# Attention stage: rounding and splitting q and k of both heads at once from the PSUM bank, with transfers that put the halves in place

**Profiler page.** The page is one execution under the profiler, slowest core; times in us unless marked ns, Lnnn a source line. Parts: engine busy times, 40 slices in busy tenths (PEclk is TensorE's granted clock), DMA queues, the critical chain, the costliest instruction groups (busy, mean ns, idle before and its releaser), DMA issues. The chain is left out here.

```text
span 3430.2 us, 57717 instructions
## 1 busy us (share of the span) xinstructions
PE 3026.6 (88%) x13750; PEld 2186.3 (64%) x13750; DVE 2580.7 (75%) x4834; ACT 1922.4 (56%) x3650; POOL 2145.3 (63%) x2647
## 2 busy tenths in 40 slices
PE   6999999999679989989999989989999999688297
PEld 4677677776446666666666666666666666466186
DVE  6888888887577777777778778778778778465654
ACT  4555555555346666666667666666666666300164
POOL 4565657555437777777777777777778778400154
PEclk9999999999889999999999999999999999799599
DMA  4000100000100000000000000000000000342144
GB/s 136 7 13 1 31 1 25 1 1 13 63 6 12 13 10 10 15 8 14 11 10 14 10 11 14 9 12 12 11 12 12 9 11 9 108 143 104 61 123 90
DMA packets 138666, 100.70 MB, mean 29 GB/s; under 512 B 83936, under 2 KB 115936, under 8 KB 138080
## 3 DMA queue, kind: packets, MB, share of 16 engines
q1 hardware_dynamic: 120160, 74.78, 8.1%
q0 software_dynamic: 7680, 12.72, 1.9%
q10 hardware_dynamic: 10496, 9.51, 0.8%
HBM read 62.76 MB, written 34.21 MB: 28 GB/s over the span
## 5 line engine op out<-in xcount | busy, mean ns | idle before, releaser
L1233 ACT ACTIVATE at_e<-at_ps_s 128x512 f32<-128x512 f32 (+3 forms) x1280 | 675.4, 531 | 495.3 <-PE at_ps_s L1340 454.1
L1138 POOL TENSOR_TENSOR at_e_lo<-at_e,at_e_hi 128x512 fp32r<-128x512 f32 x512 | 699.6, 1374 | 205.5 <-ACT at_e_hi L1237 144.0
L1318 DVE TENSOR_TENSOR at_e_lo<-at_e,at_e_hi 128x512 fp32r<-128x512 f32 (+3 forms) x768 | 519.2, 676 | 117.1 <-POOL at_e_hi L1155 114.6
L1303 DVE TENSOR_REDUCE at_part_max<-at_ps_max 128x1 f32<-128x512 f32 x768 | 516.6, 684 | 100.6 <-PE at_ps_max L1412 93.3
L1412 PE MATMUL at_ps_max<-at_k_hh,at_q_hl 128*128 128x512 f32 (+3 forms) x1280 | 501.4, 409 | 81.9 <-DVE at_part_max L1303 51.6
L1155 POOL TENSOR_SCALAR at_e_hi<-at_e 128x512 fp32r<-128x512 f32 (+3 forms) x768 | 481.6, 627 | 135.4 <-POOL at_e L1151 97.7
L1339 PE MATMUL at_ps_s<-at_q_hl,at_k_hh 128*128 128x512 f32 (+3 forms) x1280 | 480.3, 375 | 45.5 <-ACT at_e_hi L1237 22.1
L1354 PE MATMUL at_ps_o<-at_e_lo,at_v_hi 128*66 128x512 f32 (+3 forms) x1280 | 468.6, 366 | 22.3 <-POOL at_e_lo L1138 14.5
L1351 PE MATMUL at_ps_o<-at_e_hi,at_v_lo 128*66 128x512 f32 (+3 forms) x1280 | 476.0, 372 | 0.5 <-POOL at_e_hi L1155 0.5
L1340 PE MATMUL at_ps_s<-at_q_hm,at_k_lo 128*128 128x512 f32 (+3 forms) x1280 | 471.4, 368 | 0.0
L1352 PE MATMUL at_ps_o<-at_e_hi,at_v_hi 128*66 128x512 f32 (+3 forms) x1280 | 464.1, 363 | 0.0
(11 more groups left out here) (241 smaller groups left out, 5778.2 us busy)
## 6 DMA issues: line engine op xcount, KB each, us to landing
attention_t<-at_o_sb SPq DMA_DIRECT2D x128, 128.0 KB
ro_o_slab<-attention_t SPq DMA_DIRECT2D x8, 2048.0 KB, 11.0
ex_w_up<-in_w_up SPq DMA_DIRECT2D x8, 768.0 KB, 4.1
ex_w_dn<-in_w_dn SPq DMA_DIRECT2D x8, 768.0 KB, 5.9
tm_done<-in_w_in SPq DMA_DIRECT2D x8, 512.0 KB, 4.9
h_mixed<-tm_done SPq DMA_DIRECT2D x8, 512.0 KB, 2.8
la_rows<-h_mixed SPq DMA_DIRECT2D x8, 512.0 KB, 4.6
ro_rows<-h_mixed SPq DMA_DIRECT2D x8, 512.0 KB, 5.2
```

Of the source, the lines that this page charges most:

```text
L1138: pool.tensor_tensor(e_lo[sn % E_RING][:, off:], e[sn % E_RING][:, off:], e_hi[sn % E_RING][:, off:].bitcast(F32), ALU.subtract).then_inc( ...
L1233: act.activation(e[sn % E_RING][:, off:], ps_s[sn % S_RING][:, off:], ACT.Exp, scale=SCALE).then_inc(e_ready.sem, 1)
L1303: dve.tensor_reduce(part_max[:, i, u:u + 1], ps_max[n % MAX_RING][:, 0:w], AX.X, ALU.max).then_inc(max_read.sem, 1)
L1318: dve.tensor_tensor(e_lo[sn % E_RING][:, off:], e[sn % E_RING][:, off:], e_hi[sn % E_RING][:, off:].bitcast(F32), ALU.subtract).then_inc(e ...
```

**Timings so far.**

| What | us |
|---|---|
| Time, median of 3 runs (range) | 3439.38 (3438.25 to 3441.5) |
| The profiled execution's own time | 3431.96 |
| Its span | 3430.2 |
| TensorE (PE) busy in it | 3026.6 (88%) |
| VectorE (DVE) / ScalarE (ACT) / GpSimd (POOL) busy | 2580.7 / 1922.4 / 2145.3 |
| PE / DVE / ACT / POOL busy between 1800 and 1900 us | 93.43 / 80.16 / 68.44 / 76.87 |
| One ScalarE copy of 64x512 into `q_hl`, `k_hh` (lines 1223 to 1225) | 0.62 to 0.63 |
| One VectorE subtraction of 64x512, q (line 1281) and k (line 1284) | 1.02 and 0.87 |
| One GpSimd copy of 64x512 into `q_hm` (line 1168) | 0.79 |
| SyncE's waits for the transfer of maxima to DRAM, 1300 to 2800 us | 702.8 in 86 waits |

**Reference program.**

```python
latent_kv = x @ w_kv_down                       # x is layernorm(h), 256 features; latent of 128
kv = latent_kv @ w_kv_up
k, v = (kv[..., :HD], kv[..., HD:])             # HD = 16 * 64
q = (x @ w_q).reshape(Bx, Tx, 16, 64)           # k and v are reshaped in the same way
att = jnp.einsum('bqhd,bkhd->bhqk', q, k) * 64 ** -0.5
att = jnp.where(causal, att, -jnp.inf)
y = jnp.einsum('bhqk,bkhd->bqhd', jax.nn.softmax(att, axis=-1), v)
return y.reshape(Bx, Tx, HD) @ w_out            # w_out is applied in the router stage
```

**Modification.** The projection of q or k for a pair lands in a bank with both heads' rows. ScalarE now rounds it from the bank into `parts` and VectorE subtracts from the bank for the low part, all 128 partitions at once, only in the jobs with odd `hh`. Four transfers for each block of 512 tokens put the first head's halves in place (`place_first`) and a fifth keeps the second head's parts in DRAM (`second`), from where the next job, with even `hh`, reads them in four transfers for each block (`place_second`). The GpSimd copies into `q_hm` are gone. v is rounded by ScalarE and split by VectorE from its bank, without the copy to `v_raw`. The bank of the projections and the three banks of the maxima become one ring of four.

```diff
-    S_RING, E_RING, O_RING, MAX_RING = 2, 5, 2, 3
+    S_RING, E_RING, O_RING, M_RING = 2, 5, 2, 4
...
-        q_raw = sb("at_q_raw", [P, T])
-        k_raw = sb("at_k_raw", [P, T])
-        v_raw = [sb(f"at_v_raw{i}", [P, KPQ, 2, HD]) for i in range(2)]
-
-        q_hl = [sb(f"at_q_hl{h}", [P, T], F32R) for h in range(2)]
-        q_hm = [sb(f"at_q_hm{h}", [P, T], F32R) for h in range(2)]
-        k_hh = [sb(f"at_k_hh{h}", [P, T], F32R) for h in range(2)]
-        k_lo = [sb(f"at_k_lo{h}", [P, T], F32R) for h in range(2)]
+
+        Q_HI, Q_LO, K_HI, K_LO = range(4)
+        parts = [sb(f"at_parts{i}", [P, 4, QB], F32R) for i in range(2)]
+        q_both = [sb(f"at_q_both{h}", [P, 2, T], F32R) for h in range(2)]
+        k_both = [sb(f"at_k_both{h}", [P, 2, T], F32R) for h in range(2)]
+        q_hl, q_hm = [t[:, 0, :] for t in q_both], [t[:, 1, :] for t in q_both]
+        k_hh, k_lo = [t[:, 0, :] for t in k_both], [t[:, 1, :] for t in k_both]
...
         mask_qk = sb("at_mask_qk", [P, QB], BF16)
-        ps_max = [psum(f"at_ps_max{i}", [P, QB]) for i in range(MAX_RING)]
+        ps_m = [psum(f"at_ps_m{i}", [P, QB]) for i in range(M_RING)]
         ps_s = [psum(f"at_ps_s{i}", [P, QB]) for i in range(S_RING)]
         ps_o = [psum(f"at_ps_o{i}", [VW, QB]) for i in range(O_RING)]
-        ps_m = psum("at_ps_m", [P, QB])
         zeros = e[0]
...
+            after = NP + NP // 2
             if hh % 2 == 1:
+
                 for n in range(NP):
                     at[n + n // 2].append(("proj", n, n // 2 + n % 2 * NQB))
-            first, after = 3 if hh % 2 == 1 else 1, NP + NP // 2
-            for c in range(NQB):
-                at[first - 1 + (3 if hh % 2 == 1 else 2) * c].append(("split", c, c))
+                    at[n + n // 2 + 1].append(("low", n, n // 2))
+                for c in range(NQB):
+                    at[3 * c + 2].append(("place", c, c))
+                ready = [3 * c + 6 for c in range(NQB)]
+            else:
+
+                at[0] += [("place", c, c) for c in range(NQB)]
+                ready = [2 + c for c in range(NQB)]
             if projects_values(hh, rnd, runs):
                 for c in range(NQB):
                     at[after + 1 + 2 * c].append(("v", c, c))
                     at[after + 2 + 2 * c].append(("v_split", c, c))
 
-            last = NS - 2
+            first, last = ready[0], NS - 2
             for n, (i, u) in enumerate(UNITS):
-                s = max(first + n * (last - first) // NU, first + 3 * (i // KPQ))
+                s = max(first + n * (last - first) // NU, ready[i // KPQ])
...
 
+            def place_first(g, hh, j, c):
+
+                t, cs = parts[c % 2][:].bitcast(F32), slice(c * QB, (c + 1) * QB)
+                own, other = slice(0, HD), slice(HD, P)
+                sp.wait_ge(s_full.sem, s_full.done(g - 1))
+                sp.sem_inc(placing_begun, 1)
+                sp.wait_ge(hi_ready.sem, hi_ready.done(j, 2 * c + 1))
+                sp.dma_start(q_both[0][own, :, cs].bitcast(F32),
+                             t[own, Q_HI:Q_HI + 1, :].broadcast_to([HD, 2, QB])).then_inc(placed[c].sem, 16)
+                sp.wait_ge(lo_ready.sem, lo_ready.done(j, 2 * c + 1))
+                sp.dma_start(q_both[0][other, 0, cs].bitcast(F32), t[own, Q_LO, :]).then_inc(placed[c].sem, 16)
+                sp.wait_ge(hi_ready.sem, hi_ready.done(j, 2 * c + 2))
+                sp.dma_start(k_both[0][other, 0, cs].bitcast(F32), t[own, K_HI, :]).then_inc(placed[c].sem, 16)
+                sp.wait_ge(lo_ready.sem, lo_ready.done(j, 2 * c + 2))
+                sp.dma_start(k_both[0][own, :, cs].bitcast(F32), t[own, K_HI:K_LO + 1, :]).then_inc(placed[c].sem, 16)
+                sp.wait_ge(placed[c].sem, placed[c].done(g))
+                sp.dma_start(second[c], t[other, :, :]).then_inc(kept[c].sem, 16)
+
+            def place_second(g, hh, j, c):
+                t, cs = second[c], slice(c * QB, (c + 1) * QB)
+                own, other = slice(HD, P), slice(0, HD)
+                sp.wait_ge(s_full.sem, s_full.done(g - 1))
+                sp.sem_inc(placing_begun, 1)
+                sp.wait_ge(kept[c].sem, kept[c].done(j))
+                sp.dma_start(q_both[1][own, :, cs].bitcast(F32),
+                             t[:, Q_HI:Q_HI + 1, :].broadcast_to([HD, 2, QB])).then_inc(placed[c].sem, 16)
+                sp.dma_start(q_both[1][other, 0, cs].bitcast(F32), t[:, Q_LO, :]).then_inc(placed[c].sem, 16)
+                sp.dma_start(k_both[1][other, 0, cs].bitcast(F32), t[:, K_HI, :]).then_inc(placed[c].sem, 16)
+                sp.dma_start(k_both[1][own, :, cs].bitcast(F32), t[:, K_HI:K_LO + 1, :]).then_inc(placed[c].sem, 16)
...
-                sp.wait_ge(pv_done.sem, pv_done.done(g - 1))
+                sp.wait_ge(s_full.sem, s_full.done(g - 1))
...
+                        if what in ("proj", "v"):
+                            bank = ps_m[order.index((what, n)) % M_RING]
                         if what == "proj":
                             act.wait_ge(proj_full.sem, proj_full.done(j, n + 1))
-                            cs = slice((c % NQB) * QB, (c % NQB + 1) * QB)
-                            if c < NQB:
-                                if c == 0:
-
-                                    act.wait_ge(los.sem, los.done(g))
-                                act.activation(q_raw[:, cs], ps_m[:], ACT.Copy).then_inc(proj_drained.sem, 1)
+                            c, kind = n // 2, (Q_HI, K_HI)[n % 2]
+
+                            if c < 2:
+                                act.wait_ge(placed[c + 2].sem, placed[c + 2].done(g - 1))
+                                act.wait_ge(kept[c + 2].sem, kept[c + 2].done(j - 1))
                             else:
-                                act.activation(k_raw[:, cs], ps_m[:], ACT.Copy).then_inc(proj_drained.sem, 1)
+                                act.wait_ge(placed[c - 2].sem, placed[c - 2].done(g + 1))
+                                act.wait_ge(kept[c - 2].sem, kept[c - 2].done(j))
+                            act.activation(parts[c % 2][:, kind, :], bank[:], ACT.Copy).then_inc(hi_ready.sem, 1)
...
-                            act.wait_ge(v_split.sem, v_split.done(jv, c - 1))
+                            act.wait_ge(pv_done.sem, pv_done.done(g - 1))
                             act.wait_ge(v_full.sem, v_full.done(jv, c + 1))
-                            act.activation(v_raw[c % 2][:], ps_m[:].rearrange("p (t h n) -> p t h n", t=KPQ, h=2),
-                                           ACT.Copy).then_inc(v_drained.sem, 1)
-                        elif what == "split":
-                            cs = slice(c * QB, (c + 1) * QB)
-
-                            act.wait_ge(pv_done.sem, pv_done.done(g - 1))
-                            act.wait_ge(proj_drained.sem, proj_drained.done(j, 2 * (c + 1)))
-                            act.activation(q_hl[hn][hi, cs], q_raw[hi, cs], ACT.Copy).then_inc(q_hi.sem, 1)
-                            act.activation(k_hh[hn][hi, cs], k_raw[hi, cs], ACT.Copy).then_inc(k_hi.sem, 1)
-                            act.activation(k_hh[hn][other, cs], k_raw[hi, cs], ACT.Copy).then_inc(k_dup.sem, 1)
+                            act.activation(v_hi[bv][:, c * KPQ:(c + 1) * KPQ, :, 0:HD],
+                                           bank[:].rearrange("p (t h n) -> p t h n", t=KPQ, h=2),
+                                           ACT.Copy).then_inc(v_rounded.sem, 1)
...
                     for what, n, c in todo[s]:
-                        if what == "split":
-                            cs = slice(c * QB, (c + 1) * QB)
-                            dve.wait_ge(pv_done.sem, pv_done.done(g - 1))
-                            dve.wait_ge(q_hi.sem, q_hi.done(g + 1, c + 1))
-                            dve.tensor_tensor(q_hl[hn][other, cs], q_raw[hi, cs], q_hl[hn][hi, cs].bitcast(F32),
-                                              ALU.subtract).then_inc(los.sem, 1)
-                            dve.wait_ge(k_hi.sem, k_hi.done(g + 1, c + 1))
-                            dve.tensor_tensor(k_lo[hn][hi, cs], k_raw[hi, cs], k_hh[hn][hi, cs].bitcast(F32),
-                                              ALU.subtract).then_inc(los.sem, 1)
+                        if what == "low":
+                            hi, lo = ((Q_HI, Q_LO), (K_HI, K_LO))[n % 2]
+                            bank = ps_m[order.index(("proj", n)) % M_RING]
+                            dve.wait_ge(hi_ready.sem, hi_ready.done(j, n + 1))
+                            dve.tensor_tensor(parts[c % 2][:, lo, :], bank[:], parts[c % 2][:, hi, :].bitcast(F32),
+                                              ALU.subtract).then_inc(lo_ready.sem, 1)
...
-                    pe.wait_ge(los.sem, los.done(g, 2 * (qb + 1)))
-                    pe.wait_ge(q_hi2.sem, q_hi2.done(g, qb + 1))
+                    pe.wait_ge(placed[qb].sem, placed[qb].done(g))
...
+                order = fills(todo)
+
+                def fresh(what, n):
+
```

(76 more changed lines are left out.)

**After the run.** Slower: a run takes 5.2% more time than it did.

The changed kernel takes 3619.0 us (median of 4 runs, 3617.44 to 3626.16) against 3439.55 us before: the ratio is 1.0525, 95% interval 1.0507 to 1.0544. It is slower by 179.5 us.

The account below looks back on a forecast made before the run. TensorE, busy 93.43 us of 100, was taken to bound the attention stage; 15 us lost and 1 to 3 at a lower clock, less 6 gained, made about +10 us per pair, times 16 +160: 3595 us, range 3490 to 3690.

Parts of the forecast that it names:

- SyncE's order: At a job's start, the placing transfers stand behind SyncE's wait for the last block's maxima, and TensorE waits for them.
- The halt without projections: In each job without projections, TensorE wants block 0's placing transfers at step 2 and stands still some 10 us.
- the landing time: Placing transfers of block 0 land some 2.2 us after issue, by the row of a 128 KB load.
- The halt in projecting jobs: In a projecting job TensorE wants the placing transfers at step 6, so perhaps 3 us are lost.
- The refilling of the parts buffers: In a projecting job, 2 us lost where ScalarE may not refill the two buffers before they are kept in DRAM.
- The clock: After TensorE's halts a lower granted clock costs some 1 to 3 us more per pair of jobs.
- The gain: Work taken off ScalarE, VectorE and GpSimd gives back TensorE idle time and slow clock, some 6 us per pair.
- The sum: Losses less gain over the attention stage: about +10 us per pair, times 16 pairs +160 us, 3595 us.
- The way to a gain that the prediction named: Last maxima read earlier, SyncE free at the job's start, transfers hidden: about 5 us gained per pair, 3360 us; faster 0.07.

**Why the prediction was right, and which of its terms were off.**

In this part a pair is the two jobs of two heads, of which the kernel has 16; the placing transfers are those that put a head's halves of q and k where the matmuls read them; a halt is a stretch in which TensorE waits for them.

**The cause: SyncE's order, as forecast.** The prediction said that the second head's placing transfers would stand behind SyncE's wait for the last block's maxima, and TensorE behind them. The changed kernel halts TensorE 15.1 us in every pair of jobs (211.6 us in 14 halts) for these transfers, and during the first half of a halt almost nothing moves. The main cause of the slowdown is the wait of 8.7 us for a 2 KB transfer of 512 pieces of 4 bytes, which SyncE has to sit out before it may issue the transfers that TensorE needs next. With that one transfer in pieces of 16 bytes, and nothing else changed, its wait fell to 2.3 us and the kernel from 3619.0 to 3426.2 us, 0.39% under the kernel before. With the second head's transfers issued ahead of that wait the kernel took 3446.9 us.

**The halt without projections: predicted 10 us, measured 15.1.** The step that failed most is the landing time. It was taken as 2.2 us from the load of a weight of 128 KB; the placing transfers take a median of 5.9 us, with 3 MB of them issued within some 10 us. With an eighth of the bytes they landed in 2.2 us, which is the time that the prediction used, and the halt was 12.3 us. So landing accounts for 2.8 of the 5.1 us. The rest lies before the issue: in the halt shown, two weight loads (1954.94 and 1955.41) went out ahead of the first placing transfer (1956.08), where the prediction had put it at the place of the first weight load, and TensorE stood still 3.0 us after the maxima were issued (at 1947.90, they at 1944.91), where the prediction had 4.3. The Trainium skill, "DMA: Bandwidth & Descriptors", section "Anatomy of one DMA — SWDGE (gpsimd) path", gives about 2 us per transfer plus its bytes over 436 GB/s, for transfers that GpSimd issues; SyncE's transfers of 16 to 64 KB in the run with an eighth of the bytes landed in 1.7 to 2.2 us, which agrees with the first term. "SBUF — State Buffer" of the Trainium skill, section "Door 1: The DMA port swizzle (why `[64,N]` ≈ `[32,N]`)", puts a transfer on 64 partitions at about 218 GB/s at most; the placing transfers are on 64 partitions, and the trace shows 228 and 229 GB/s with the DMA engines fully busy, a little above that figure.

**The halt in projecting jobs: predicted 3 us, measured 3.3** (45.8 us in 14 halts). It is gone when SyncE's wait is short.

**The refilling of the parts buffers: predicted 2 us on TensorE, measured at most 0.8.** ScalarE waited for parts to be kept, 134.1 us in 26 waits, about 9.5 us per pair. TensorE never waited more than 0.3 us at a time for ScalarE, but 11.3 us in 14 waits, 0.8 us per pair, for VectorE's low parts, which come behind ScalarE's. With the maxima in pieces of 16 bytes ScalarE's waits for kept parts are gone, and one wait of 2.4 us for VectorE's low parts is left.

**The clock: predicted 1 to 3 us, read as about 2.** The granted clock fell to 0.50 in the halts, the lower of its two levels (1.2 of 2.4 GHz), and was 0.77 in the 5 us after the one shown. Matmuls of 512 columns just after this halt and 4 us later (in the first pair of rows one starts 0.42 us before the next, in the second 0.23 us):

```profile
1964.38 0.63 PE L1347 MATMUL at_ps_s<-at_q_both,at_k_both 128*128 128x512 f32 x1
1964.80 0.63 PE L1348 MATMUL at_ps_s<-at_q_both,at_k_both 128*128 128x512 f32 x1
```

```profile
1968.55 0.39 PE L1359 MATMUL at_ps_o<-at_e_hi,at_v_lo 128*66 128x512 f32 x1
1968.78 0.40 PE L1360 MATMUL at_ps_o<-at_e_hi,at_v_hi 128*66 128x512 f32 x1
```

The slow spacing lasts 3.2 to 5.9 us after the twelve halts between 1149 and 2762 us, 4.8 on average. At 0.42 in place of 0.23 us that is an estimated 2.2 us lost per pair. The projections of k took 652 ns in place of 600, another 0.4 us for the eight of a pair. Against the kernel before no loss shows, as TensorE is busy nearly as long there (first two rows of the table below); against the kernel without placing transfers TensorE is busy 3.4 us longer per pair with the same matmuls, and these two readings make 2.6 of them.

**The gain: predicted 6 us per pair, measured 8 to 10.** Two errors. A pair of jobs was taken as 100 us and is 123.6. And the gain was read from TensorE's idle time in one stretch of that length, of which it took 6 us; outside the halts the idle time per pair fell from 9.2 to 1.3 us. With all placing transfers left out the kernel took 3274.1 us, ratio 0.9535 to the kernel before, so 160 us over 16 pairs is what the saved work of ScalarE, VectorE and GpSimd is worth. Part of that is TensorE itself, 3.1 us per pair less busy with the same matmuls; why, beyond a granted clock of 1.00 where it was 0.99, stays open.

The same twelve pairs in four kernels, us per pair:

| Kernel | Time | TensorE busy | Halts | Other idle time | Granted clock |
|---|---|---|---|---|---|
| before | 123.6 | 114.4 | none | 9.2 | 0.99 |
| changed | 134.5 | 114.8 | 15.2 and 3.2 | 1.3 | 0.93 |
| changed, maxima in pieces of 16 bytes | 122.7 | 113.8 | 8.3 | 0.7 | 0.96 |
| second head earlier, its transfers and all others of placing left out | 112.4 | 111.3 | none | 1.1 | 1.00 |

**The sum.** Forecast were +10 us per pair and 3595 us (16 times 10 would make 3599); measured are +10.9 and 3619.0. That the number is so close is in part luck, because two misses cancelled: the halts cost more and the saved work gave more. The whole is about -160 us for the saved work and +340 for the transfers and their place in SyncE's order; of these some 190 go with the 4-byte pieces and SyncE's wait for them (3619.0 against 3426.2), and some 150 remain, of which the halts of 8.0 us that are left make 16 times 8.0 = 128. The way to a gain that the prediction named, SyncE being free at the job's start because VectorE has the last maxima ready much earlier, did not come about: they were issued only 3.0 us before TensorE stood still.

**Open:** which part of the gain belongs to the ring of four banks and which to the work taken off the engines; neither was tried alone. In the run without transfers q and k are zero, and that such data cost TensorE the same time was not tested by itself. What speaks for it: with seven eighths of the columns zero TensorE was busy 113.9 us per pair, and 113.8 in the run with pieces of 16 bytes, whose data are full.

**What to carry to other kernels.**

Before work is moved from busy engines to transfers, look at the queue that will issue them: what stands ahead of them in program order, and how long each of its waits is. In the kernel before SyncE waited 8.2 us for each block's maxima (702.8 us in 86 waits), and none of TensorE's listed waits was for a transfer; once TensorE needed the transfers behind that wait, shortening it took 193 us off the kernel. Transfers that the next stage needs at its start are best issued before such a wait, and a small transfer whose pieces are 4 bytes is worth reshaping first: here that alone took back more than the 180 us that the change had cost.

**What was not expected of the hardware.**

- A transfer of 2 KB in 512 pieces of 4 bytes held SyncE 8.7 us on average; the same 2 KB in 128 pieces of 16 bytes held it 2.3 us.
- It also holds up what is issued behind it: placing transfers issued while it was under way landed after 8.6 to 9.5 us, and after 5.4 to 6.0 us with the pieces of 16 bytes; halts of 11.1 and 6.7 us followed. A weight load of 128 KB between them landed after 8.9 and 2.2 us. The Trainium skill, "DMA: Bandwidth & Descriptors", section "Queues, rings and completion order", says that each DMA engine takes up the descriptors of one ring in their order; the two runs agree with that. In the trace with pieces of 4 bytes the DMA engines were busy 0.46 and 0.73 of the time at 70 and 113 GB/s in the ten microseconds after the issue, and 1.07 at 228 GB/s after that:

```profile
1890.00:1895.00 5.00, 1.13 (x6) 0.62 (x4) 1.87 (x2) 1.70 (x4) 3.69 (x6) 0.95 0.46 70
1895.00:1900.00 5.00, 0.00 (x0) 0.00 (x0) 0.00 (x0) 0.00 (x0) 0.00 (x0) 0.50 0.73 113
1900.00:1905.00 5.00, 1.94 (x7) 1.85 (x8) 0.82 (x4) 0.00 (x0) 0.00 (x0) 0.50 1.07 228
```

- Transfers issued earlier weren't free either: with the second head placed earlier the kernel was 173 us slower than the same kernel without the transfers. Per pair TensorE waited 4.3 us for placing transfers and 3 us for ScalarE, which itself waited for stores (6.6 us the longest) and for kept parts (8.5 us the longest).
